# Laying a tile's feed-forward and input matmuls out over ten stages of a two-recurrence scan instead of nine

## What was changed

`TILE_SLOTS`, the number of tile matmuls per stage, goes for stages 0 to 11 from 12, 12, 12, 12, 0, 0, 12, 12, 0, 6, 12, 24 to 9, 9, 9, 21, 0, 0, 9, 15, 6, 6, 9, 21. The input products start at stage 8 instead of 9, and those by the leading parts of x come first, behind a wait for x itself; the wait for x's remainder stands ahead of the last twelve. The bound that puts a stage among the `busy` ones is 15 instead of 12 at `i == 3` and 6 instead of 0 elsewhere, so that stage 3 is kept free of late work and stage 9 is not.

```diff
-TILE_SLOTS = {at: 0 for at in range(4 * TILE_LAG)} | {0: 12, 1: 12, 2: 12, 3: 12, 6: 12, 7: 12, 9: 6, 10: 12, 11: 24}
+TILE_SLOTS = {at: 0 for at in range(4 * TILE_LAG)} | {0: 9, 1: 9, 2: 9, 3: 21, 6: 9, 7: 15, 8: 6, 9: 6, 10: 9, 11: 21}
...
-    busy = {at for at, matmuls in TILE_SLOTS.items() if matmuls > (12 if at % 4 == 3 else 0)}
+    busy = {at for at, matmuls in TILE_SLOTS.items() if matmuls > (15 if at % 4 == 3 else 6)}
...
+                def product(c, k, w, x):
+                    out = gates_of(RZ_BANK, tile)[:, c] if c < 4 else gates_of(N_BANK, tile)[:, c - 2]
+                    nc.tensor.matmul(out.rearrange("p s b -> p (s b)"), w[:, k, c * P:(c + 1) * P], x[:, k],
+                                     start=False, stop=True, skip_group_check=True)
+
+                pe.wait_ge(x_ready, tile + 1)
+                for c, k, w in itertools.product(range(6), range(2), (ih_hi, ih_mid)):
+                    product(c, k, w, x_rows(x_hi, tile))
+                    yield
                 pe.wait_ge(x_mid_ready, tile + 1)
-                for c in range(6):
-                    out = gates_of(RZ_BANK, tile)[:, c] if c < 4 else gates_of(N_BANK, tile)[:, c - 2]
-                    for k in range(2):
-                        hi = x_rows(x_hi, tile)[:, k]
-                        for w, x in ((ih_hi, hi), (ih_hi, x_mid[:, k]), (ih_mid, hi)):
-                            nc.tensor.matmul(out.rearrange("p s b -> p (s b)"), w[:, k, c * P:(c + 1) * P], x,
-                                             start=False, stop=True, skip_group_check=True)
-                            yield
+                for c, k in itertools.product(range(6), range(2)):
+                    product(c, k, ih_hi, x_mid)
+                    yield
...
-                started = {0: gate_up, 6: down, 9: inputs}
+                started = {0: gate_up, 6: down, 8: inputs}
```

## The program it belongs to

```python
# oscillator: four Runge-Kutta stages per step, drive = x[t]
dq = q - q ** 3 / 3.0 - p + drive + jnp.tanh(q) @ coupling.T + bias
dp = EPSILON * (q + ALPHA - BETA * p)
...
# feed-forward on the oscillator's trace, added to x
gate = jax.nn.silu((q_trace @ gate_w8) * gate_scale)
up = (q_trace @ up_w8) * up_scale
x = x + ((gate * up) @ down_w8) * down_scale
...
# GRU over the new x
gi = x @ W_ih + b_ih;  gh = h @ W_hh + b_hh
r = sigmoid(i_r + h_r);  z = sigmoid(i_z + h_z);  n = tanh(i_n + r * h_n)
h = (1.0 - z) * n + z * h
```

## Baseline

| | before |
|---|---|
| time, median of 3 | 731.18 us |
| profiled execution | 730.76 us, span 728.9 us on the slowest core |
| TensorE matmul busy | 608.5 us (83%), 15977 |
| TensorE weight load busy | 520.1 us (71%) |
| VectorE busy | 568.4 us (78%), 3872 |
| ScalarE busy | 295.4 us (41%) |
| GpSimd busy | 357.5 us (49%) |
| chain that ended last | VectorE 37%, TensorE 24%, ScalarE 14%, issue 8% |

### Its profile

One profiled execution on the slowest core, in us unless ns is written; L12 is line 12 of the kernel. 1 busy time (PEld: TensorE's weight loads), 2 busy tenths in 40 slices (PEclk: granted clock), 3 DMA queues, 4 the chain that ended last, 5 costly groups with the idle time before them and its releaser, 6 DMA issues.

```text
span 728.9 us, 42014 instructions; the slowest of 8 cores (724.7 to 728.9 us)
## 1 busy us (share of the span) xinstructions
PE 608.5 (83%) x15977; PEld 520.1 (71%) x15978; DVE 568.4 (78%) x3872; ACT 295.4 (41%) x1646; POOL 357.5 (49%) x1481
## 2 busy tenths in 40 slices
PE   8789873688989889888888899999999888988733
PEld 3345553678888788877777788888888788877721
DVE  5563848898888888887777788878888999887645
ACT  3345242334645335534333344433334443433221
POOL 5469774545544544454445455444445554451140
PEclk9999855555555555555555555555555555555555
DMA  7910000000000000000000000000000000000000
GB/s 193 337 39 2 0 2 2 4 4 5 4 4 5 4 5 4 5 4 4 6 4 4 5 4 5 4 3 5 4 5 4 4 5 5 3 5 11 2 0 7
DMA packets 4589, 13.21 MB, mean 18 GB/s; under 512 B 930, under 2 KB 2274, under 8 KB 4260
## 3 DMA queue, kind: packets, MB, share of 16 engines
q1 hardware_dynamic: 4240, 10.33, 4.7%
q10 hardware_dynamic: 148, 0.20, 0.1%
HBM read 10.27 MB, written 0.26 MB: 14 GB/s over the span
## 4 chain that ended last, share of the span: by engine, by line
DVE 37%; PE 24%; ACT 14%; issue 8%; POOL 1%; DVEq 0%; POOLq 0%
PE s_ps L1462 10%; ACT r_th L1357 8%; DVE r_rec L1683 8%; DVE r_rec L1672 7%; DVE r_th_mid L1658 5%; DVE r_rec L1664 4%; PE s_ps L1481 4%; ACT r_sq L1360 3%; DVE c_diff L1729 2%; ACT c_n L1425 2%; PE s_ps L2118 2%; PE s_ps L1551 2%; PE s_ps L1590 1%; DVE c_e L1734 1%; DVE c_n_in L1724 1%
## 5 line engine op out<-in xcount | busy, mean ns | idle before, releaser
L1462 PE MATMUL s_ps<-r_th,w_c_mid 128*128 128x2 bf16 x2048 | 177.7, 170 | 60.5 <-ACT r_th L1357 59.4
L1357 ACT ACTIVATE r_th<-r_rec 128x4 f32<-128x4 f32 x512 | 105.0, 205 | 260.8 <-DVE r_rec L1683 256.8
L1462 PEld LDWEIGHTS s_ps<-r_th,w_c_mid 128*128 128x128 bf16 x2048 | 136.4, 104 | 91.9 <-ACT r_th L1357 82.8
L1304 POOL TENSOR_TENSOR r_scaled<-r_coef,r_rec 128x8 f32<-128x8 f32 x512 | 102.2, 200 | 171.9 <-DVE r_rec L1672 86.5
L1462 PE MATMUL s_ps<-r_th,w_c_hi 128*128 128x2 bf16 x2048 | 166.9, 165 | 0.0
L1317 POOL TENSOR_TENSOR r_rec<-r_scaled,r_rec 128x8 f32<-128x8 f32 x512 | 104.2, 203 | 97.0 <-DVE r_rec L1687 32.2
L1481 PE MATMUL s_ps<-hidden,w_hh_hi 128*128 128x2 bf16 x1536 | 145.6, 165 | 3.2 <-DVE hidden L1706 3.2
L1481 PE MATMUL s_ps<-hidden,w_hh_mid 128*128 128x2 bf16 x1536 | 145.3, 165 | 0.0
L1462 PEld LDWEIGHTS s_ps<-r_th,w_c_hi 128*128 128x128 bf16 x2048 | 142.1, 107 | 0.2
L1481 PE MATMUL s_ps<-c_h_mid,w_hh_hi 128*128 128x2 bf16 x1536 | 134.7, 165 | 0.0
L1462 PE MATMUL s_ps<-r_th_mid,w_c_hi 128*128 128x2 bf16 x2048 | 126.9, 166 | 0.4 <-DVE r_th_mid L1658 0.2
(11 more groups left out here) (343 smaller groups left out, 1564.6 us busy)
## 6 DMA issues: line engine op xcount, KB each, us to landing
l_w<-in_w_gate_up SPq DMA_DIRECT2D x1, 1408.0 KB, 18.1
g_w_f<-in_gate_w SPq DMA_DIRECT2D x1, 768.0 KB, 6.8
g_w_f<-in_up_w SPq DMA_DIRECT2D x1, 768.0 KB, 9.0
g_w_f<-in_down_w SPq DMA_DIRECT2D x1, 768.0 KB, 11.3
g_ih<-in_w_ih SPq DMA_DIRECT2D x1, 768.0 KB, 12.8
c_w<-in_w_hh SPq DMA_DIRECT2D x1, 768.0 KB, 14.4
l_qkv<-in_w_qkv SPq DMA_DIRECT2D x1, 768.0 KB, 20.0
l_w<-in_w_down SPq DMA_DIRECT2D x1, 704.0 KB, 19.6
```

The lines of the kernel that those rows point to most:

```text
L1304: TT(scaled[:], coef[:, i], h_i, ALU.mult).then_inc(scaled_ready, 1)
L1357: nc.scalar.activation(th[:], q, ACT.Tanh).then_inc(tanh_ready, 1)
L1462: return nc.tensor.matmul(out[:, n * B:(n + 1) * B], w[:, m, n * P:(n + 1) * P], x[:, m], start=False, stop=True, skip_group_check=True)
```

## On the chip

Slower: a run takes 0.54% more time than it did.

The changed kernel takes 734.71 us (median of 4 runs, 734.2 to 735.37), the kernel before 731.2 us on the same chip: ratio 1.0054, 95% interval 1.0041 to 1.0068, so 0.4 to 0.7% slower.

A forecast was written before the change was run, and what follows sets the result against it. The prediction took a serial chain through all engines once per stage (tanh, remainder, oscillator matmuls, next state) as the bound. 731.2 + 5.8 - 1.6 + 0.5 = 735.9, rounded down to 735.5 us, 8 in 10 between 731.5 and 738.

The forecast's parts named there:

- Main cause: Start of stage 3: VectorE's gate multiplication waits for the later 24th gate product and delays the oscillator's remainder; slower, chance 0.80.
- The 21 tile matmuls in stage 3: TensorE, stages 3 and 11: the 21 matmuls meet no recurrent matmuls of the cell and fit, at no cost.
- the size of the wait's price: Stage 3: remainder 0.18 us late, nothing given back by VectorE's serial chain behind it; 32 tiles x 0.18 = 5.8 us.
- such stages: Stages that are long anyway: part of the wait may overlap them, so 735.9 was rounded down to 735.5 us.
- the relief of TensorE: Stages 0, 1, 2, 6, 10, 11: three fewer matmuls mostly buy slack; credit up to 0.05 us per tile, 1.6 in all.
- the input products' wait for the new x: Stage 9: input products by x's leading parts find x written just in time; no separate cost given.
- That 36 matmuls just fit: TensorE, stage 2: 36 matmuls, one every 27 ns, end their issue just before tanh is ready; stage takes 1.00 us.
- The other outcome that was weighed: Long stages are TensorE queue overruns, gate wait mostly hidden: 0.08 us back in two stages per tile, 727 us; faster: 0.10.
- the late layers' work: Late layers' work moving from stage 3 to the fuller stages 7 to 9 adds perhaps 0.5 us.

## Afterwards

### Why the prediction was right, and which of its terms were off

The forecast was slower, 735.5 us, between 731.5 and 738; the kernel takes 734.71 us against 731.2, a ratio of 1.0054 (1.0041 to 1.0068). The direction and its main cause hold. The terms behind the sum are each off, and that they nearly cancel is luck.

**Main cause, shown.** In the scan, VectorE multiplies a tile's 24 gate products by their scales at the start of stage 3, in front of the oscillator's own work in its queue. With 9 instead of 12 tile matmuls per stage the 24th product is no longer done at the end of stage 1 but in the middle of stage 2's tile work. VectorE now idles for it (0.29 us in the tile looked at, 7.3 us over the 32 tiles, 0.0 before), and stage 3, on the oscillator's serial chain, takes 1.23 us instead of 1.11 in the median: +3.34 us over the scan. With the gate products moved back to stages 0 and 1, and 21 tile matmuls still in stage 3, the stage fell to 1.11 us and the ratio to 1.0022; with them three matmuls later still, the stage rose to 1.31 us and the ratio to 1.009. Timed in one set, these two kernels took 731.62 and 735.81 us, beside 729.74 us for the kernel before. The 21 tile matmuls in stage 3 cost nothing by themselves, as forecast.

**Missed: the size of the wait's price.** The forecast took the tanh's remainder, which stands behind the multiplication in VectorE's queue, to come 0.18 us late, and everything behind it in stage 3 to be a serial chain that gives nothing back: 32 x 0.18 = 5.8 us. That was too dear: the stage grew by 0.12 us, in 28 tiles, so the sum by 3.34 us. The multiplication started 0.45 us after the state, not 0.49, since it followed the end of the 24th product by 0.03 us where 0.07 was assumed. The remainder came 0.15 us late. And the distance from the remainder to the sums shrank from 0.29 to 0.26 us, most of it since the cube between them followed the remainder after 0.07 instead of 0.09 us, so the chain did give something back.

The number of tiles was too high as well. Only 31 tiles have their stage 3 beside a running oscillator, as the first 16 stages have no tile work and the last tile's follow the last step. In three of the 31 the wait was hidden: there the 24th product started before the state (at 201.42 against 201.43 us, 338.36 against 338.41 and 133.49 against 133.55), where in the tile looked at it started 0.25 us after it. In two of them stage 2 runs long anyway, before (1.34 and 1.29 us) as after (1.36 and 1.30); in the first one the GRU has not begun, and its matmuls don't stand in front. The forecast had taken 0.4 us off for such stages, which was right in kind.

**Missed: the relief of TensorE.** A credit of up to 1.6 us was given for stages with 33 instead of 36 matmuls. It is not there. In the first 19 tiles, where hardly any late work mixes in, the intervals of stages 0, 1, 2, 6, 10 and 11 sum to the same within 0.1 us, and the new layout of stages 6 to 11 alone left the kernel at a ratio of 1.0 (0.999 to 1.0011). So the input products' wait for the new x cost nothing either, as forecast. That 36 matmuls just fit, so that fewer only buy slack, was the right reading, and it should have been held to. The other outcome that was weighed, 0.08 us back in two stages of every tile, was put at 727 us; 64 x 0.08 = 5.1 us would make it 726.1, and no run shows any of it.

**Missed: the late layers' work.** The forecast had 0.5 us for work that moves out of stage 3 into the fuller stages 7 to 9. The changed kernel's scan is 4.6 us longer, of which 3.34 are stage 3; the rest, 1.3 us, is this. It is the small difference of large terms: stage 10 grows by 2.81 us, above all in three tiles (1.6 instead of 1.0 us), since groups of 12 late matmuls that start every 53 ns (0.64 us) now queue behind 30 others in stage 9, while stages 4, 1, 14 and 15 shrink by 2.9 us and the others grow by 1.3. With the gate wait gone and the late work as changed, a scan 1.3 us longer and a ratio of 1.0022 (1.001 to 1.0033) remained. That this rest is the late work follows from the stages in which it stands; a kernel with the late work moved and nothing else was not run. Putting late work back into stage 3 took stage 10's loss away (+0.01 us) but did not help: behind 33 matmuls instead of 24 it made stage 4 longer by 2.28 us than before, and the ratio was 1.0075 (1.0058 to 1.0093).

So a wait taken at 5.8 us was 3.3, a credit of 1.6 was 0, and a term of 0.5 was 1.3: 4.7 us by the terms forecast, rounded down to 4.3, and 4.6 by the stages measured. The timed medians differ by only 3.5 us, as the part behind the scan was 1.0 us shorter in the profile, which stays unexplained. The 3.3 us for the wait rest on the profiles; between separately timed sets, 1.0054 and 1.0022 put it at 2.3 us, with intervals wide enough for 3.3.

The Trainium skill, "Perfetto Trace Analysis", section "Optimization Strategy", says to find the gaps of the engine in question and which semaphore and which instruction end them. Here that is the row of the gate multiplication, idle 0.0 us before and 7.3 us after, ended by the tile's matmuls; VectorE's busy share, 78% in both kernels, did not show it.

### What to carry to other kernels

Before evening out a producer's work, list for each signal it gives which instruction waits for it and where that one stands in its own engine's queue: what is delayed is the last product of a group, not the average. A consumer placed ahead of the critical work in its engine's queue passes on what a delay exceeds its slack by (here the consumer started 0.38 us later, the critical operation behind it 0.15 us later, and the next tanh 0.12 us later).

Here stages of a software pipeline took the same 1.00 us with 24 and with 36 matmuls, and levelling them gave nothing; it filled stages that had room for other work, and that work then overran.

### What the runs showed of the hardware

The late attention's matmuls with 64 x 64 weights start every 53 ns, those with 128 x 128 weights every 27 ns, both at a granted clock of 0.5 (1.2 GHz), so fewer weights cost twice the time. The columns make the difference: weights with 128 rows and 64 columns, in the same attention behind the scan, start every 53 ns as well (at 691.4 to 692.0 us, kernel after). That these matmuls move 16 columns through the array and the others 2 to 8 does not: with 128 x 128 weights and 17 columns moved, they start about every 28 ns (granted clock 0.5, kernel after, TensorE):

```profile
105.80 0.17 PE L568 MATMUL a_ps<-a_v_hi,a_p_mid 128*128 128x17 bf16 x1
105.83 0.17 PE L568 MATMUL a_ps<-a_v_hi,a_p 128*128 128x17 bf16 x1
105.86 0.17 PE L568 MATMUL a_ps<-a_v_mid,a_p 128*128 128x17 bf16 x1
```

The timeline of the weight loads, kernel after, shows the change of pace:

```profile
502.24 0.10 PEld L1586 LDWEIGHTS s_ps<-x,w_ih_hi 128*128 128x128 bf16 x1
502.27 0.10 PEld L1586 LDWEIGHTS s_ps<-x,w_ih_mid 128*128 128x128 bf16 x1
...
502.52 0.15 PEld L2122 LDWEIGHTS s_ps<-t_v_hi,t_pr 64*64 64x64 bf16 x1
502.58 0.15 PEld L2122 LDWEIGHTS s_ps<-t_v_mid,t_pr 64*64 64x64 bf16 x1
```

The Trainium skill, "TensorE: Matmul & The Clock Gate", section "Weight-path perf modes — Fast Weight Load (FWL) and DoubleRow", says that the fast weight load is on only for 128 weights that are not float32. The rows agree: 0.03 us from load to load with 128 columns, 0.05 to 0.06 with 64.
